# Sharing two slots of a mixture-of-experts stage between pairs of experts

### Which function is being tuned?

```python
x = h.reshape(-1, 256)                                   # 4096 tokens
logits = x @ router_w                                    # 14 experts
assignments = jnp.argmax(logits, axis=-1)
weights = softmax(logits) at assignments
hid = gelu(einsum('nd,edf->nef', x, w1) + b1)            # 256 -> 512, exact gelu
all_out = einsum('nef,efd->ned', hid, w2) + b2           # 512 -> 256
moe_out = all_out[n, assignments[n]] * weights
out = h_before_layernorm + moe_out
```

### Which lines change?

The number of full slots that always run falls from 38 to 34, and two shared slots are added, at places 24 and 28. A shared slot holds the last 64 or fewer tokens of one expert in its rows 0 to 63 and those of another in rows 64 to 127. The plan counts which experts end so, takes up to four of those ends out of the full slots, and writes tables for the halves. In a shared slot the tokens are the stationary operand of the first layer and the weights of each half stream, so the hidden values come out by token; VectorE adds the bias, ScalarE applies gelu, TensorE turns the result in four transposes, ScalarE copies it, and the second layer is done by halves. Weights of the halves are loaded into memory of their own during slots 12 to 17. The slot loops are written out, the transposes of the plan's rows come one slot later, and the conditional part covers 11 places.

```diff
 W2N = 16
 W2C = E * FC * D // W2N
 NSLOT = NTOK // P + E - 1
-EVEN = NTOK // P + E // 2 - 1
+PAIRS, PAIR0, APART = 2, 24, 4
+HALVES, HALVES_TOLD = 2 * PAIRS, 8
+EVEN = NTOK // P + E // 2 - 1 - HALVES
+ALWAYS = EVEN + PAIRS
+PLACES = NSLOT + PAIRS
+PAIR_IN = 16 * (HALVES + PAIRS + HALVES)
 REGION = NTOK + P
 PAD0 = 8
 REC = 264
@@ -53,7 +58,6 @@
 HEAD = -(-(HEADT * P - E * (P - 1)) // P)
 LOOSE = 7
 RECS = 8
...
 def run_slots(engine, step, first, last, used_tab, begin=0):
 
 
-    run_steps(engine, lambda i, k: step(i, k, (0, EVEN)), begin, EVEN + last, HEAD + 1, LOOPED, RECS)
+    for i in range(begin, ALWAYS + last):
+        step(i, i % RECS, (0, ALWAYS))
     used = engine.value_load(used_tab[0:1, 0:1], min_val=0, max_val=NSLOT)
     with engine.If(used > EVEN):
-        for i in range(EVEN + first, NSLOT + last):
-            step(i, i % RECS, (EVEN, NSLOT))
+        for i in range(ALWAYS + first, PLACES + last):
+            step(i, i % RECS, (ALWAYS, PLACES))
+
+
+def paired_slot(t):
+
+    return PAIR0 <= t < PAIR0 + APART * PAIRS and (t - PAIR0) % APART == 0
+
+
+def pair_of(t):
+
+    return (t - PAIR0) // APART
+
+
+def record_arrivals(t, r):
+
+    return sum(32 if paired_slot(n) else 16 for n in range(r, t + 1, RECS))
 
 
...
+        w2_half = arena[:, 4608:4608 + HALVES * FC * D].rearrange("p (n j) -> p n j", n=HALVES)
+        hid_pair = arena[:, 4608 + HALVES * FC * D:4608 + HALVES * FC * D + F]
+        w1_half = tok[:, E * D:E * D + PAIRS * KC * F].rearrange("p (n j) -> p n j", n=PAIRS)
+        b1_pair = tok[:, E * D + PAIRS * KC * F:E * D + PAIRS * (KC + 1) * F].rearrange("p (n j) -> p n j", n=PAIRS)
...
+            def half_place(n, h):
+
+                return PLACES + n if h else PAIR0 + APART * n
+
+            def half_weights(n, part):
+
+                of_half = [sp.value_load(expert_tab[0:1, half_place(n, h):half_place(n, h) + 1], min_val=0, max_val=E - 1)
+                           for h in (range(2) if part == 2 else (part,))]
+                if part < 2:
+                    sp.dma_start(w2_half[:, 2 * n + part, :], w2e[bass.ds(of_half[0], 1)].rearrange("o p j -> (o p) j"))\
+                        .then_inc(s["pair_in"], 16)
+                    return
+                sp.dma_start(w1_half[:, n, :], w1[bass.ds(of_half[1], 1)].rearrange("o p j -> (o p) j"))\
+                    .then_inc(s["pair_in"], 16)
+                for h in range(2):
+                    sp.dma_start(b1_pair[h * RG:(h + 1) * RG, n, :], b1r[bass.ds(of_half[h], 1), :].broadcast_to([RG, F]))\
+                        .then_inc(s["pair_in"], 16)
+
             def load_slot(i, k, part):
                 if isinstance(i, int) and i == HEAD:
 
                     sp.wait_ge(s["plan_ok"], 3)
                     for r in range(RING):
                         sp.wait_ge(rec_out[r], arrivals(NT - RING + r, r, RING, 16))
+                if i == HEAD + 1:
+                    sp.wait_ge(s["halves_ok"], HALVES_TOLD)
+                n, part = divmod(i - HEAD - 1, 3)
+                if 0 <= n < PAIRS:
+                    half_weights(n, part)
                 e = sp.value_load(expert_tab[0:1, bass.ds(i, 1)], min_val=0, max_val=E - 1)
                 at = sp.value_load(base_tab[0:1, bass.ds(i, 1)], min_val=0, max_val=E * REGION)
 
                 def load_record():
                     need(sp, s["g_y"], i - RECS + 1)
                     need(sp, s["g_token"], i - RECS + 1)
-                    sp.dma_start(slot_rec[:, k, :], routed[bass.ds(at, P), :]).then_inc(rec_in[k], 16)
+                    if not paired_slot(i):
+                        sp.dma_start(slot_rec[:, k, :], routed[bass.ds(at, P), :]).then_inc(rec_in[k], 16)
+                        return
+                    other = sp.value_load(base_tab[0:1, PLACES + pair_of(i):PLACES + pair_of(i) + 1], min_val=0,
+                                          max_val=E * REGION)
+                    for h, row in enumerate((at, other)):
+                        sp.dma_start(slot_rec[h * RG:(h + 1) * RG, k, :], routed[bass.ds(row, RG), :]).then_inc(rec_in[k], 16)
 
...
             def plan_counts():
                 dve.wait_ge(s["count_psum"], 1)
-                plan(dve.tensor_scalar(counts[:, :], count, -1.0, None, ALU.add))
+                for n, short in enumerate((1, 1 + RG)):
+                    plan(dve.tensor_scalar(counts[:, n], count, -float(short), None, ALU.add))
                 plan(dve.tensor_tensor(origin[:, 0:E], count, region0[0:NSLOT, :], ALU.add))
                 plan(dve.memset(origin[:, E:E + 1], float(E * REGION + P * NSLOT)))
...
-                return sums_of(ends)
+                plan(dve.tensor_copy(plan_i[:, :, :], counts[:, :, :]))
+                settle()
+                plan(dve.tensor_scalar(plan_i[:, :, :], plan_i[:, :, :], 7, None, ALU.arith_shift_right))
+                settle()
+                plan(dve.tensor_copy(ends[:, 0, :, PAD0:], plan_i[:, :, :]))
+                settle()
+                plan(dve.tensor_tensor(ends[:, 0, 1, PAD0:], ends[:, 0, 1, PAD0:], ends[:, 0, 0, PAD0:], ALU.subtract))
+                settle()
+                at = sums_of(2)
+                plan(dve.scalar_tensor_tensor(ends[:, at, 0, PAD0:], ends[:, at, 1, PAD0:], -float(HALVES),
+                                              ends[:, at, 0, PAD0:], ALU.max, ALU.add))
+                settle()
+                return at
 
...
             def plan_tables():
                 dve.wait_ge(s["rows_psum"], 1)
-                dve.tensor_copy(expert_tab[:, HEAD:], bank(7)[0:1, HEAD:NSLOT]).then_inc(s["plan_ok"], 1)
-                dve.tensor_copy(base_tab[:, HEAD:], bank(7)[0:1, P + HEAD:P + NSLOT]).then_inc(s["plan_ok"], 1)
+                for n, table in enumerate((expert_tab, base_tab)):
+                    dve.tensor_copy(table[:, HEAD:PAIR0], bank(7)[0:1, n * P + HEAD:n * P + PAIR0]).then_inc(s["plan_ok"], 1)
+
+            def plan_halves(at):
+
+                plan(dve.scalar_tensor_tensor(half_from[:, 0:E], ends[0:1, at, 0, PAD0:], -float(P), origin[0:1, 0:E],
+                                              ALU.mult, ALU.add))
+                plan(dve.memset(half_from[:, E:E + 1], float(E * REGION - RG)))
+                plan(dve.scalar_tensor_tensor(passed_half[:, :, :],
+                                              ends[0:1, at, 1, PAD0:].unsqueeze(1).broadcast_to([1, HALVES, E]), -1.0,
+                                              slot_row[0:1, 0:HALVES].unsqueeze(2).broadcast_to([1, HALVES, E]),
+                                              ALU.mult, ALU.is_lt))
+                settle()
+                plan(dve.tensor_tensor(half_rise[:, :], half_from[:, 1:E + 1], half_from[:, 0:E], ALU.subtract))
+                plan(dve.tensor_reduce(expert_half[:, :], passed_half[:, :, :], AX.X, ALU.add))
+                settle()
+                plan(dve.tensor_tensor(risen_half[:, :, :], passed_half[:, :, :],
+                                       half_rise[:, :].unsqueeze(1).broadcast_to([1, HALVES, E]), ALU.mult))
+                plan(dve.tensor_scalar(expert_half[:, :], expert_half[:, :], float(E - 1), None, ALU.min))
+                settle()
+                plan(dve.tensor_reduce(base_half[:, :], risen_half[:, :, :], AX.X, ALU.add))
+                settle()
+                plan(dve.tensor_scalar(base_half[:, :], base_half[:, :], half_from[:, 0:1], float(RG), ALU.add, ALU.add))
+                settle()
+
+            def later_tables():
+
+                for n, (table, of_half) in enumerate(((expert_tab, expert_half), (base_tab, base_half))):
+                    spread = table[:, PAIR0:PAIR0 + APART * PAIRS].rearrange("o (h r) -> o h r", r=APART)
+                    halves = of_half[:, :].rearrange("o (n h) -> o n h", h=2)
+                    between = (APART - 1) * PAIRS
+                    at = n * P + PAIR0
+                    dve.tensor_copy(spread[:, :, 0], halves[:, :, 0]).then_inc(s["halves_ok"], 1)
+                    dve.tensor_copy(table[:, PLACES:], halves[:, :, 1]).then_inc(s["halves_ok"], 1)
+                    dve.tensor_copy(spread[:, :, 1:], bank(7)[0:1, at:at + between].rearrange("o (h r) -> o h r", r=APART - 1))\
+                        .then_inc(s["halves_ok"], 1)
+                    dve.tensor_copy(table[:, PAIR0 + APART * PAIRS:PLACES], bank(7)[0:1, at + between:n * P + NSLOT])\
+                        .then_inc(s["halves_ok"], 1)
 
...
+            def add_bias(i):
+                n = pair_of(i)
+                dve.wait_ge(s["pair_in"], PAIR_IN)
+                need(dve, s["g_turned_psum"], n)
+                dve.wait_ge(s["g_hT_psum"], i + 1)
+                dve.tensor_tensor(hid_pair, hid_bank(i % 2), b1_pair[:, n, :], ALU.add).then_inc(s["g_biased"], 1)
+
             def finish_slot(u, r):
                 p, q = r % 2, r % 4
-                e = dve.value_load(expert_tab[0:1, bass.ds(u, 1)], min_val=0, max_val=E - 1)
+                if u == PAIR0:
```

(147 more changed lines are left out.)

20 lines of the change are left out of this document (8 added, 12 removed).

### What does the profiler show before the change?

One profiled execution on the slowest core, in us unless ns is written; L12 is line 12 of the kernel. 1 busy time (PEld: TensorE's weight loads), 2 busy tenths in 40 slices (PEclk: granted clock), 3 DMA queues, 4 the chain that ended last, 5 costly groups with the idle time before them and its releaser, 6 DMA issues.

```text
span 492.7 us, 13958 instructions
## 1 busy us (share of the span) xinstructions
PE 479.8 (97%) x4290; PEld 384.0 (78%) x4291; DVE 335.6 (68%) x1021; ACT 331.6 (67%) x804; POOL 243.9 (50%) x428
## 2 busy tenths in 40 slices
PE   8999999999999999999999999998999999999996
PEld 6544444567888888888888888877898999999995
DVE  3577665657788989999898999998573333333332
ACT  2765666569988998898898889886553334333432
POOL 3468764344444456474655657472555333233333
PEclk9999999999999999999999999999999999999999
DMA  8989997500001223313322221227465876675631
GB/s 305 284 195 298 297 311 207 177 2 2 1 2 39 51 88 98 98 61 87 100 57 91 67 59 51 67 84 227 152 220 160 266 229 203 207 232 192 193 131 37
DMA packets 35025, 69.32 MB, mean 141 GB/s; under 512 B 6592, under 2 KB 21826, under 8 KB 34960
## 3 DMA queue, kind: packets, MB, share of 16 engines
q1 hardware_dynamic: 31168, 59.40, 40.3%
q0 software_dynamic: 3360, 8.84, 4.8%
q10 hardware_dynamic: 432, 0.26, 0.2%
HBM read 57.61 MB, written 11.35 MB: 140 GB/s over the span
## 4 chain that ended last, share of the span: by engine, by line
PE 65%; DVE 6%; issue 4%; ACT 3%; POOL 2%; POOLq 0%; ACTq 0%; DVEq 0%
PE psum L1532 13%; PE psum L1545 12%; PE psum L1459 9%; PE psum L1436 6%; PE psum L1423 6%; PE psum L1415 6%; PE psum L1383 5%; PE psum L1488 5%; PE psum L1282 5%; DVE arena L912 1%; POOL tok L528 1%; POOL out L614 1%; ACT arena L1145 0%; DVE smax L901 0%; ACT arena L1181 0%
## 5 line engine op out<-in xcount | busy, mean ns | idle before, releaser
L1532 PEld LDWEIGHTS psum<-arena,ring 128*128 128x128 f32 x608 | 73.5, 192 | 2.6 <-issue 0.6
L1532 PE MATMUL psum<-arena,ring 128*128 128x128 f32 x608 | 74.1, 275 | 0.5 <-issue 0.5
L1545 PE MATMUL psum<-w_s,arena 128*128 x304 | 71.9, 380 | 0.0
L1215 ACT ACTIVATE arena<-psum 128x256 f32<-128x256 f32 x38 | 14.6, 385 | 81.7 <-PE psum L1282 74.8
L1036 DVE SCALAR_TENSOR_TENSOR arena<-psum,slot_rec,arena 128x256 f32<-128x256 f32 x38 | 18.4, 484 | 69.3 <-PE psum L1545 69.0
L556 POOL TENSOR_TENSOR ov<-o_n,v_s 128x256 f32<-128x256 f32 x32 | 26.1, 817 | 77.8 <-DVE o_n L794 77.8
L1545 PEld LDWEIGHTS psum<-w_s,arena 128*128 128x128 f32 x304 | 55.0, 190 | 6.1
L1181 ACT ACTIVATE arena<-kT,head_mask 128x256 f32<-128x256 f32 x128 | 59.3, 531 | 0.0
L614 POOL DMA_INDIRECT out<-arena,token_of x38 | 38.8, 1022 | 19.0 <-POOL token_of L606 14.1
L901 DVE TENSOR_REDUCE smax<-psum 128x16 f32<-128x1024 f32 x32 | 39.2, 1224 | 12.6 <-PE psum L1436 12.6
L1145 ACT ACTIVATE arena<-arena 128x1024 f32<-128x1024 f32 x32 | 33.8, 1057 | 19.0 <-DVE arena L912 18.9
(11 more groups left out here) (206 smaller groups left out, 1072.9 us busy)
## 6 DMA issues: line engine op xcount, KB each, us to landing
ring<-w SPq DMA_DIRECT2D x38, 512.0 KB
w_s<-ctxT SPq DMA_DIRECT2D x15, 768.0 KB, 8.5
w_s<-w SPq DMA_DIRECT2D x16, 448.0 KB, 3.4
slot_rec<-routed SPq DMA_DIRECT2D x38, 132.0 KB
tok<-x SPq DMA_DIRECT2D x16, 256.0 KB, 7.8
w_s<-xT SPq DMA_DIRECT2D x12, 256.0 KB, 6.8
routed<-pad_rec SPq DMA_DIRECT2D x1, 1980.0 KB, 8.6
tok<-b SPq DMA_DIRECT2D x14, 128.0 KB, 3.1
```

The costliest lines, as they stand in the source:

```text
L1532: mm = pe.matmul(hid_bank(p)[:, f * P:(f + 1) * P], w1_s[:, r, c * F + f * P:c * F + (f + 1) * P], xgT[:, p, c * P:(c + 1) * P], start=c = ...
L1545: mm = pe.matmul(bank(2 + q, D), hidT[:, q, f * P:(f + 1) * P], w2_s[:, bass.ds(e * (FC * D) + f * D, D)], start=f == 0, stop=f == FC - 1)
```

### How fast was the old version?

| what | value |
|---|---|
| time, median of 3 (lowest to highest) | 495.55 us (494.43 to 496.55) |
| the profiled execution's own time | 494.51 us |
| its span in the profile | 492.7 us |
| granted clock of TensorE | 1.0 |
| TensorE busy | 479.8 us (97%) |
| VectorE, ScalarE, GpSimd busy | 335.6, 331.6, 243.9 us |
| moved by DMA | 69.32 MB, mean 141 GB/s |

### Did it help?

Change in run time: -0.49%.

Over 18 runs each, the kernel before takes 495.8 us and the changed one 493.0 us (491.72 to 494.95): a ratio of 0.9951, with a 95% interval of 0.9936 to 0.9965. It is faster by half a per cent, about half of what was forecast.

What follows compares the result with a forecast made beforehand. The prediction took a never-resting TensorE to bound the expert stage. Its sum was -7.46 (slots) + 2.0 (shared slots) + 0.5 (plan) + 0.2 (waits) = -4.8 us, giving 490.8 us, range 489.0 to 494.2.

Steps and rivals of the forecast that it cites:

- 38 slots become 36 and 34 full ones suffice: Expert stage: 36 slots in place of 38 take 7.46 us off, provided four experts have a short end.
- the two column halves run side by side: Shared slots: matmuls of both 64-column halves overlap, keeping the layers near 1.78 and 1.73 us.
- a shared slot costs 1.0 us more than a full one: Expert stage: each shared slot costs about 1.0 us extra, so two cost about 2.0 us.
- The four transposes: Shared slot: four transposes of hidden values add 4 x 0.11 = 0.44 us.
- 0.4 was put for overlap: Shared slot's two layers: imperfect overlap of the halves' matmuls, up to 0.45 us a layer, put at 0.4 a slot.
- 0.2 was put: Shared slot: bias and gelu hide behind the 1.95 us of turn and second layer, short by perhaps 0.2 us.
- the longer plan costs 0.5 us by delaying a normalisation: VectorE: the longer plan delays a normalisation or two, costing 0.5 us.
- first-layer weights are asked for three slots ahead, so I charge 0.2 us for waits: Expert stage: the halves' weights and biases, some 3.6 MB within six slots, cause only 0.2 us of waits.
- a conditional part that runs: Expert stage: over 34 full slots add 11 slots of 3.73 us, to 532 us; slower by over 0.5% had 0.08 overall.
- halves that run one after the other: Shared slots: no overlap adds 3.5 us each, ending near 498 us; slower by over 0.5% had 0.08 overall.

Runs made afterwards that it cites:

- few bytes: The changed kernel, but each of the ten loads for the halves brings only its first 64 columns; 493.15 us, ratio 0.9935 to the kernel before.

### Why the prediction missed the size

**The cause of the measured outcome.** The forecast was 4.8 us less; the expert stage became 2.72 us shorter, 132.28 us in place of 135.00. The change takes two slots of 3.73 us off a TensorE that never rests, 7.46 us, pays 2.04 us back for the two shared slots, and loses 2.67 us waiting for records in slots 12 to 17. SyncE is behind that last sum: it issues every load in turn, 2.24 us a slot for two loads and two register reads, and the ten loads for the halves brought it to 24.94 us for six slots where TensorE needs 22.4. Its lead was short as these began: the record of slot 11 went out 5.31 us before its turn, and records took 4.3 to 5.0 us to land. With the same ten loads and all their bytes issued by ScalarE after its work for slots 12 to 17, the eight slots from 10 to 18 took 29.85 us in place of 32.53, and the stage 129.59 in place of 132.28. With no loads at all and SyncE merely kept busy as long, they took 31.24. So 1.39 us of the 2.67 are SyncE's time alone, and the other 1.28 need the added loads as well.

**That 38 slots become 36 and 34 full ones suffice: right.** The conditional part does not run, and a step of a full slot is 3.73 us as before.

**That the two column halves run side by side: right.** It was inferred from the scores of attention, which ran on quarters of the array at 68 ns a record. In the shared slot the two halves' matmuls start within 0.01 us of each other and the first layer takes 1.86 us against 1.78. The Trainium skill, page TensorEngine Tiling (Array Packing), section Key Properties, says that different tiles of the array can load weights and multiply in parallel; the trace agrees.

**That a shared slot costs 1.0 us more than a full one: right in sum, 1.03 measured, not in its parts.** The four transposes took the 0.44 us forecast. The layers ran only 0.08 and 0.14 us longer, where 0.4 was put for overlap, and TensorE never waited for bias and gelu, where 0.2 was put. That the sum fits is luck: parts put too high made up for one left out. This one, 0.37 us, is four gaps of 0.06 to 0.11 us where work by halves and work on the whole array meet. The same section of the Trainium skill says that a change of tiling mode drains TensorE; the gaps lie where that would put them, though no run here isolates them.

**That the longer plan costs 0.5 us by delaying a normalisation: the delay came and cost more, and a gain that was left out paid for it; the sum is 0.03.** Before, the transposes of the plan's rows held TensorE up, so that the step of slot 6 took 4.81 us (TensorE's timeline of the kernel before, line 1599 the transposes):

```profile
...
366.03 1.95 PE L1532 MATMUL psum<-arena,ring 128*128 128x128 f32 x16
...
370.10 0.20 PE L1599 MATMUL psum<-ident,slot_e 45*1 45x45 f32 x1 [0.17 <-DVE slot_b L1012]
...
370.84 2.02 PE L1532 MATMUL psum<-arena,ring 128*128 128x128 f32 x16 [0.51 <-issue]
...
```

A slot later TensorE does not wait for them, and the step of slot 6 takes 3.73. What is won, 1.08 us, is lost again in slots 7 and 8, whose steps take 4.00 and 4.64 us in place of 3.81 and 3.73. The two transposes are now at the end of slot 7. In slot 8, which lost 0.91 us, the normalisation of slot 9 comes after VectorE's ten small copies and TensorE stands idle 0.56 us before the turn (the same timeline after the change, line 1769 the transposes, line 1419 the turn of slot 9):

```profile
...
368.25 1.95 PE L1669 MATMUL psum<-arena,ring 128*128 128x128 f32 x16
...
371.98 1.95 PE L1669 MATMUL psum<-arena,ring 128*128 128x128 f32 x16
...
375.81 0.20 PE L1769 MATMUL psum<-ident,slot_e 45*1 45x45 f32 x1
...
375.98 2.05 PE L1669 MATMUL psum<-arena,ring 128*128 128x128 f32 x16
378.59 0.44 PE L1419 MATMUL psum<-ident,arena 128*128 128x128 f32 x2 [0.56 <-DVE arena L1125]
...
380.62 1.95 PE L1669 MATMUL psum<-arena,ring 128*128 128x128 f32 x16
...
```

**The step that failed: "first-layer weights are asked for three slots ahead, so I charge 0.2 us for waits".** The waits are 2.67 us. The lead was that of the ring, which says how early a load may be issued, not how early SyncE gets to it. The prediction counted the megabytes of the halves and not their issues. It also looked at the weights only, while the record, last in SyncE's order for a slot, is wanted a step sooner: record 17 was issued at 405.77 us for a turn that could have begun at 408.30 + 1.78 = 410.08, and took 4.89 us to its normalisation. With 0.2 replaced by 2.67 and the plan's 0.5 by 0.03 the forecast's sum would be -2.8 us, close to the 2.72 measured. The ways to the other side that it named, a conditional part that runs and halves that run one after the other, did not come.

**What the bytes did.** They were the nearest rival, since the DMA engines were full (share 1.00 and 1.02 between 390 and 400 us). With 64 columns of each load moved in place of all, the eight slots still took 32.33 us. With all bytes, issued by ScalarE, there was no wait, though a record took up to 6.5 us from issue to landing: SyncE was some 10 us ahead. With all bytes issued by SyncE in every second slot there was none either, at a DMA share of 0.99 and 1.01 from 400 to 410 us. Bytes alone cost nothing here; their 0.2 us showed only where records went out late. Of the 2.67 us, 1.39 came back with SyncE's time alone, about 1.1 more with the added loads at few bytes, and these 0.2 with their full size. Whether these 1.1 us are the number of packets or the small size of them in that run stays open. So does whether SyncE itself could have issued the ten loads without a wait some slots later: ScalarE's came 13.9 us later than SyncE's had, when SyncE had gained that lead, and through ScalarE's own queue.

### What carries over to other kernels?

An engine that only issues loads has a budget too: add up its issues and register reads for a step and hold them against the step of the engine that bounds the kernel, before counting bytes. SyncE had 1.5 us to spare in a step of 3.73, and extra loads of 1.1 to 3.3 us in six steps running overdrew it; put into every second step, or issued later by another engine, the same loads cost nothing. Look at the lead as well: an overdraft of 24.94 - 22.4 = 2.5 us hurt because the lead was 5.31 us and a record took nearly 5 to land; without the extra loads it grew to 10.27 us in six slots. The Trainium skill, page DMA: Bandwidth & Descriptors, section Rules for kernel authors, says that spreading DMAs over engines brings no bandwidth and saves only sequencer issue time; with the loads moved to ScalarE the waits went at the same bytes, which agrees, though the move made the loads later too.

### What was not expected of the hardware?

- A DMA whose address comes from a register takes about 0.55 us of SyncE, and a register read from a table in SBUF about 0.55 us: from a record's issue to the next weights' lie one issue and two reads, 380.34 - 378.68 = 1.66 us, and from there to the next record's issue, one issue alone, 380.92 - 380.34 = 0.58 us (the kernel without the loads for the halves). For this time the size of the load made no difference: with 32 KB in place of 512 KB the record of slot 17 went out 24.87 us after that of slot 11, and 24.94 with all bytes.
- A record of 132 KB, issued right behind 512 KB of weights, took 3.71 us from issue to its use where the DMA engines were busy 0.72 of the time between (the run with SyncE kept busy and no loads), 4.77 us at 0.86 (few bytes) and 4.89 us at 1.01 (the changed kernel).
- Between matmuls on column halves and matmuls on the whole array TensorE leaves gaps of 0.06 to 0.11 us, four to a shared slot. No run isolates them.
